# Sixteen expert tiles planned from the first six pairs' routing, and the result sums of pairs two to seven moved to POOL

### Which function is being tuned?

```python
x = x + attention(layernorm(x))
x = x + ffn(layernorm(x))
x = x + state_space(layernorm(x))
x = x + ffn(layernorm(x))

def ffn(x, router_w, router_b, W1, b1, W2, b2):       # 8 experts, the 2 best of each token, D_FF = 512
    logits = jnp.einsum('bsd,de->bse', x, router_w) + router_b
    topk_scores, topk_idx = jax.lax.top_k(logits, 2)
    topk_gates = jax.nn.softmax(topk_scores, axis=-1)
    combine = sum over k of topk_gates[k] * one_hot(topk_idx[k], 8)
    for each expert e:
        h = relu(x @ W1[e] + b1[e])
        out = out + (h @ W2[e] + b2[e]) * combine[..., e]
```

### Which lines change?

The plan of an expert pass is made in two parts. The early plan uses the counts after six of the eight pairs: it rounds each expert's count down to full tiles, and takes the first sixteen of these. It needs the scatters of pairs zero to five alone. The late plan (the other 23 tiles, counts rounded up, less what was taken) is worked out in five pieces that stand between tiles: in the first pass the pieces follow tiles two to six, in the second tiles zero to four. In the first pass the last pair's logits, marks, gates and slots also stand between the first tiles. POOL scatters the last pair between its stores of results, SyncE writes all the tails between its loads, and the filler ahead of the expert tiles is gone, as are the two fillers of four products at the end of the attention; those at the end of the space stage stay. The weights of the first tiles are copied ahead, and the maps for the space stage are prepared within the last attention pair. Both transposes of tiles share one bank. In the space stage POOL does the twelve additions that bring the results of pairs two to seven into x, which VectorE did before.

```diff
+SCATTER_AT = 2, 0
+PLAN_AT = 2, 0
...
+EARLY = 16
+EARLY_GROUPS = EARLY // GROUP - 1
...
 def tensor_late(pe, m, s, loads):
     pe.wait_ge(loads.late, 16 * LATE)
-    pe.wait_ge(s.x1, NPAIR)
-    pe.transpose(m.bank[2][:, 0:E * FB], m.b1_rows[0:E * FB, :], m.c["ident"][0:E * FB, 0:E * FB])
+    pe.wait_ge(s.x1, NPAIR - 1)
+    pe.transpose(m.bank[1][:, 256:256 + E * FB], m.b1_rows[0:E * FB, :], m.c["ident"][0:E * FB, 0:E * FB])
     pe.wait_ge(s.late_act, 1)
     pe.transpose(m.bank[0][:, 0:128], m.b_in[:], m.c["ident"])
     pe.transpose(m.bank[0][:, 128:256], m.w_out[:], m.c["ident"]).then_inc(s.late_pe, 1)
...
+    def early_counts(self, dve, upto):
+        nc, m = self.nc, self.m
+        dve.wait_ge(self.s.moved, upto.k + 1)
+        self.own(dve, nc.vector.tensor_tensor(self.count[:], m.next_slot[:], m.c["base"], ALU.subtract))
+    def rounded(self, dve, shift):
+        v = self.nc.vector
+        self.own(dve, v.tensor_scalar(self.tiles[:], self.count[:], 1.0 / P, shift, ALU.mult, ALU.add))
+        self.own(dve, v.tensor_scalar(self.tiles[:], self.tiles[:], ROUND, None, ALU.add))
+        self.own(dve, v.tensor_scalar(self.tiles[:], self.tiles[:], -ROUND, None, ALU.add))
...
+    def early_plan(self, dve):
+        v, m = self.nc.vector, self.m
+        self.rounded(dve, 0.5 / P - 0.5)
+        self.own(dve, v.tensor_tensor_scan(self.tiles_to[:], m.c["ones"][:, 0:E], self.tiles[:], 0.0, ALU.mult, ALU.add))
+        self.own(dve, v.tensor_tensor(self.tiles[:], self.tiles_to[:], self.tiles[:], ALU.subtract))
+        self.own(dve, v.tensor_scalar(self.untaken[:], self.tiles_to[:], float(EARLY), None, ALU.min))
+        self.own(dve, v.scalar_tensor_tensor(self.untaken[:], self.tiles[:], float(EARLY), self.untaken[:],
+                                             ALU.min, ALU.subtract))
+        self.own(dve, v.scalar_tensor_tensor(self.first[:], self.tiles[:], -float(P), m.c["base"], ALU.mult, ALU.add))
+        self.owners(dve, 0, EARLY)
+        self.first_rows(dve, 0, EARLY)
+        v.tensor_copy(m.plan[:, 0:EARLY], self.row[:, 0:EARLY])
+        self.digit_sums(dve, 0, EARLY)
+        self.digits_out(0, EARLY_GROUPS)
+    def late_counts(self, dve, last):
+        v, m, s = self.nc.vector, self.m, self.s
         dve.wait_ge(s.moved, last.k + 1)
-        nc.vector.tensor_copy(m.plan[:, NTILE + NGROUP:], m.next_slot[:]).then_inc(s.tails_at, 1)
-        own(nc.vector.tensor_tensor(self.count[:], m.next_slot[:], m.c["base"], ALU.subtract))
...
-        nc.vector.scalar_tensor_tensor(m.plan[:, NTILE:NTILE + NGROUP], self.three[:, 1:], float(E ** GROUP),
-                                       self.four[:, 0:NGROUP], ALU.mult, ALU.add).then_inc(s.planned, 1)
+        v.tensor_copy(m.plan[:, NTILE + NGROUP:], m.next_slot[:]).then_inc(s.tails_at, 1)
+        self.own(dve, v.tensor_tensor(self.count[:], m.next_slot[:], m.c["base"], ALU.subtract))
+        self.rounded(dve, 0.5 - 0.5 / P)
...
+    def early_planned(self, eng, last):
+        eng.wait_ge(self.s.planned, 2 * ((last.k + 1) // NPAIR) - 1)
...
+    def tail(self, eng, e, last, rows_out):
         eng.wait_ge(self.s.tails_at, (last.k + 1) // NPAIR)
-        for e in range(half, E, 2):
-            row = eng.value_load(self.m.plan[0:1, NTILE + NGROUP + e:NTILE + NGROUP + e + 1], min_val=e * REGION,
-                                 max_val=e * REGION + B * T)
-            eng.dma_start(rows_out[bass.ds(row, P), :], self.m.zero[:, e, :]).then_inc(self.s.tails_out, 16)
+        row = eng.value_load(self.m.plan[0:1, NTILE + NGROUP + e:NTILE + NGROUP + e + 1], min_val=e * REGION,
+                             max_val=e * REGION + B * T)
+        eng.dma_start(rows_out[bass.ds(row, P), :], self.m.zero[:, e, :]).then_inc(self.s.tails_out, 16)
 def attention_and_route(ctx, nc, m, a, dram, z, loads, su, r):
...
+            if is_last(n):
+                tensor_late(pe, m, s, loads)
...
         over_pairs(body)
+        tensor_late_products(pe, m, s)
         r.tensor_ranks(pe, LAST.step(-1))
         o_transposed(LAST)
+        pe.wait_ge(s.late_act, 5)
         project_out(LAST)
-        tensor_late(pe, m, s, loads)
-        keep_busy(pe, m, e_ps, 4)
-        r.tensor_transposed(pe, LAST)
-        r.tensor_logits(pe, LAST)
-        keep_busy(pe, m, e_ps, 4)
-        r.tensor_ranks(pe, LAST)
-        tensor_late_products(pe, m, s)
...
+            if is_last(n):
+                r.early_counts(dve, n.step(-2))
+                r.vector_slots(dve, n.step(-2))
+                r.early_plan(dve)
             mask_b(n)
...
         r.vector_place(dve, LAST.step(-1))
+        first_weights(dve, LAST)
         residual(LAST)
         r.vector_norm(dve, LAST, s.x1)
         r.vector_normed(dve, LAST)
-        r.vector_choose(dve, LAST)
-        r.vector_place(dve, LAST)
-        r.vector_plan(dve, LAST)
-    def scalar(act):
...
+            if is_last(n):
+                scalar_late_maps(nc, act, m, s, loads)
...
+            if is_last(n):
+                scalar_late_copies(nc, act, m, s)
+                first_weights(act, LAST)
...
+        for q in range(EARLY_GROUPS):
+            group(q)
+        if planned:
+            planned()
+        with eng.Fori(EARLY_GROUPS, LASTQ) as q:
...
+                if isinstance(q, int) and EARLY_GROUPS - 2 <= q < EARLY_GROUPS:
+                    r.tail(sp, (q - EARLY_GROUPS + 2) * GROUP + j, last, rows_in)
+        r.early_planned(sp, last)
+        r.rows_there(sp, last.step(-2))
+        for j in range(GROUP):
+            load(j, 0, j)
+        for q in range(EARLY_GROUPS):
+            group(q)
         r.planned(sp, last)
         r.rows_there(sp, last)
-        for j in range(GROUP):
-            load(j, 0, j)
-        group(0)
-        with sp.Fori(1, LASTQ - 1) as q:
+        r.tails_there(sp, last)
...
+                if is_tile(q, j, SCATTER_AT[turn]):
+                    r.gpsimd_scatter(pool, last, rows_in)
...
-        keep_busy(pe, m, m.bank[4], (28, 34)[turn])
-        pe.wait_ge(late.late_act, 5)
+                if turn == 0 and is_tile(q, j, 0):
+                    r.tensor_logits(pe, last)
+                if turn == 0 and is_tile(q, j, 1):
+                    r.tensor_ranks(pe, last)
         transposed(NTILE * turn, 0, 0)
         hidden(NTILE * turn, 0)
         transposed(NTILE * turn + 1, 0, 1)
+        if turn == 0:
+            r.tensor_transposed(pe, last)
         over_groups(pe, group)
...
+    def vector_first(dve, last):
+        dve.wait_ge(loads.late, 16 * LATE)
+        r.early_planned(dve, last)
+        owner = experts_of(dve, 0)
+        for t in range(2):
+            second_weights(dve, t, owner[t])
...
                 result(t, q, j, owner[j])
+                if isinstance(q, int):
+                    route_after(q * GROUP + j)
                 if not ends(q, j + 2):
                     weights(j + 2, owner[j + 2])
                     hidden(t + 2, j + 2, owner[j + 2])
+                if turn == 0 and is_tile(q, j, 0):
+                    r.vector_gates(dve, last)
+        def route_after(t):
+            if turn == 0 and t == 0:
+                r.vector_logits(dve, last)
+                r.vector_marks(dve, last)
+            if turn == 0 and t == 1:
+                r.vector_place(dve, last)
+            at = t - PLAN_AT[turn]
+            if at == 0:
+                r.late_counts(dve, last)
+            if at == 1:
+                r.late_owners(dve)
+            if at == 2:
+                r.late_firsts(dve)
+            if at == 3:
+                r.late_rows(dve)
+            if at == 4:
+                r.late_digits(dve)
...
+    def scalar_first(act, last):
+        r.early_planned(act, last)
+        owner = experts_of(act, 0)
+        for t in range(3):
+            first_weights(act, t, owner[t])
...
+        x_transposed(NTILE * turn, 0)
+        if turn == 0:
+            r.scalar_norm(act, last)
         hidden(NTILE * turn, 0, owner[0])
-        over_groups(act, group)
+        x_transposed(NTILE * turn + 1, 1)
+        if turn == 0:
+            r.scalar_transposed(act, last)
+        over_groups(act, group, lambda: r.planned(act, last))
...
+    def pool_sums(pool, n):
+        first, second = (m.results[:, choice, bass.ds(n.n * 2, 2), :] for choice in range(2))
+        nc.gpsimd.tensor_tensor(second, first, second, ALU.add).then_inc(s.pool_sums, 1)
+    def pool_sum_into_x(pool, n):
+        second = m.results[:, 1, bass.ds(n.n * 2, 2), :]
+        pool.wait_ge(s.pool_sums, 2 * (n.n - 2) + 1)
+        x = m.x[:, bass.ds(n.n * 2 * D, 2 * D)]
+        nc.gpsimd.tensor_tensor(x, second.rearrange("p u d -> p (u d)"), x, ALU.add).then_inc(s.pool_sums, 1)
...
-            if n.n + 2 < NPAIR:
-                sums_of_results(dve, n.step(2))
...
-            if n.n + 2 < NPAIR:
-                sum_into_x(dve, n.step(2))
...
+            if is_last(n):
+                r.early_counts(dve, chosen)
...
         r.vector_place(dve, LAST2.step(-1))
```

(89 more changed lines are left out.)

132 lines of the change are left out of this document (73 added, 59 removed).

### What did one profiled run look like?

How to read it: one execution, slowest core, us unless ns; L and a number is a source line. 1 busy time by engine, 2 the same in 40 slices (tenths; PEclk the granted TensorE clock), 3 DMA queues, 4 the chain that set the end, 5 groups by cost and what they waited for, 6 DMA issues and landing times.

```text
span 489.6 us, 13103 instructions
## 1 busy us (share of the span) xinstructions
PE 421.3 (86%) x3593; PEld 364.7 (74%) x3593; DVE 353.0 (72%) x1509; ACT 247.3 (51%) x696; POOL 180.9 (37%) x235
## 2 busy tenths in 40 slices
PE   0499899999999978999999999678778999999940
PEld 0186677877878757789999998466666889999940
DVE  3447888887888874446989884779884548988844
ACT  1457284563745632207777761555542057777720
POOL 4699500311303112333445452005456314545530
PEclk9979999999999997599999999876776999999995
DMA  7990000000000000032222214101011212222218
GB/s 167 274 208 2 1 1 2 23 7 18 23 1 24 7 18 18 29 77 62 67 74 69 71 52 133 59 1 39 28 43 47 67 50 73 70 65 76 59 49 241
DMA packets 41052, 29.33 MB, mean 60 GB/s; under 512 B 5936, under 2 KB 37456, under 8 KB 41008
## 3 DMA queue, kind: packets, MB, share of 16 engines
q1 hardware_dynamic: 30336, 16.66, 13.3%
q0 software_dynamic: 4544, 9.38, 5.6%
q10 hardware_dynamic: 6128, 2.76, 2.1%
HBM read 16.23 MB, written 12.55 MB: 59 GB/s over the span
## 4 chain that ended last, share of the span: by engine, by line
PE 76%; DVE 10%; ACT 5%; issue 4%; DMA 4%; DVEq 0%; ACTq 0%; POOL 0%; POOLq 0%
PE banks L1595 14%; PE banks L1605 13%; PE banks L431 12%; PE banks L981 3%; PE banks L897 3%; PE banks L973 2%; PE banks L1014 2%; PE banks L1024 2%; DMA x_rows<-in_L_attn_a_x_dram 2%; PE banks L1587 2%; PE banks L915 2%; PE banks L1004 2%; PE banks L933 2%; PE banks L922 2%; PE banks L965 1%
## 5 line engine op out<-in xcount | busy, mean ns | idle before, releaser
L743 POOL DMA_INDIRECT expert_inputs<-ro_rows,ro_slots x64 | 62.4, 976 | 184.0 <-DVE ro_slots L737 169.4
L1574 POOL DMA_INDIRECT expert_results<-ex_y,ex_to x78 | 75.4, 967 | 96.2 <-DVE ex_y L1652 85.1
L1595 PE MATMUL banks<-ex_x_t,ex_w_of_tile 128*128 128x128 f32 x624 | 82.9, 276 | 1.4 <-ACT ex_x_t L1683 1.4
L1605 PE MATMUL banks<-ex_w_of_tile,ex_h 128*128 128x128 f32 x624 | 82.8, 276 | 0.9 <-DVE ex_h L1633 0.9
L1595 PEld LDWEIGHTS banks<-ex_x_t,ex_w_of_tile 128*128 128x128 f32 x624 | 75.9, 192 | 2.4 <-ACT ex_x_t L1683 2.4
L1605 PEld LDWEIGHTS banks<-ex_w_of_tile,ex_h 128*128 128x128 f32 x624 | 75.8, 192 | 1.5 <-issue 1.2
L431 PE MATMUL banks<-const 128*128 128x256 f32 x260 | 67.5, 413 | 0.0
L431 PEld LDWEIGHTS banks<-const 128*128 128x128 f32 x260 | 52.2, 208 | 7.2 <-issue 0.2
L1687 ACT COPY ex_w_of_tile<-w 128x512 f32 x78 | 48.2, 619 | 15.5 <-DVE plan L792 15.5
L1633 DVE TENSOR_SCALAR ex_h<-banks,b 128x128 f32<-128x128 f32 x156 | 46.9, 340 | 4.3 <-PE banks L1595 4.2
L1695 ACT ACTIVATE ex_h<-banks,b 128x128 f32<-128x128 f32 x156 | 48.3, 360 | 2.3 <-PE banks L1595 2.3
(11 more groups left out here) (260 smaller groups left out, 831.0 us busy)
## 6 DMA issues: line engine op xcount, KB each, us to landing
ex_x_in<-expert_inputs SPq DMA_DIRECT2D x78, 65.0 KB
w<-in_L_ffn_W_dram SPq DMA_DIRECT2D x1, 2048.0 KB, 9.7
w<-in_L_ffn_W_dram SPq DMA_DIRECT2D x8, 256.0 KB, 7.2
results<-expert_results SPq DMA_DIRECT2D x6, 256.0 KB, 4.3
expert_results<-ex_y,ex_to POOLq DMA_INDIRECT x78
expert_inputs<-zero_rows SPq DMA_DIRECT2D x2, 520.0 KB, 9.0
expert_inputs<-ro_rows,ro_slots POOLq DMA_INDIRECT x64, 2.4
results<-expert_results SPq DMA_DIRECT2D x2, 512.0 KB, 5.8
```

Source lines behind the costliest of these rows:

```text
L743: self.nc.gpsimd.indirect_dma_start(rows_out[:, :], bass.IndirectOffsetOnAxis(ap=self.slots[n.k % SETS][:, 2 * u + k:2 * u + k + 1], axis= ...
L1574: nc.gpsimd.indirect_dma_start(rows_out[:, :], bass.IndirectOffsetOnAxis(ap=to[j][:], axis=0), y[j][:], None).then_inc(stored[j], 16)
L1595: mm = pe.matmul(h_ps[j % 2][f // 2][:, P * (f % 2):P * (f % 2) + P], w1[j % GROUP][:, P * f:P * f + P], x_t[j % 2][:], start=True, stop=True)
L1605: mm = pe.matmul(y_ps[j % 2][:, 0:D], h[j % 2][:, f, :], w2[j][:, D * f:D * f + D], start=(f == 0), stop=(f == FB - 1))
```

### What were the times without the change?

| What | Value |
|---|---|
| Device time, median of 3 | 491.69 us |
| The profiled execution's own time | 491.54 us |
| Its span in the profile | 489.6 us |
| Busy: TensorE, VectorE, ScalarE, POOL | 421.3, 353.0, 247.3, 180.9 us |
| Filler products (L431), 260 with a mean of 413 ns | 67.5 us |
| First expert pass: first full tile's hidden products begin | 220.17 us |
| Second expert pass: the plan's last step; SyncE's first load of a tile; first hidden product | 387.12; 391.42; 395.68 us |
| Second pass: the scatter of the last pair ends its issue; that of pair six | 387.05; 373.1 us |
| Granted TensorE clock: 200 to 210, 350 to 380, 380 to 470 us | 0.70, 0.72, 1.00 |

### What did the forecast say?

Bound by serial routing between a stage's last residual and its first tile; net savings of 12 us (first pass), 9 us (second pass) and 1.5 us (space stage) sum to 22.5 us, giving 469.2 us, 8 times in 10 between 462 and 479.

### Did it help?

New time over old: 0.973, so faster.

The changed kernel takes 480.0 us (median of 4 runs, 477.69 to 480.74) against 492.9 us for the kernel before in the same comparison: a ratio of 0.973, with a 95% interval of 0.968 to 0.978. It is 13 us faster where 22.5 us were forecast, and it lies just outside the range of 462 to 479 us. The profiled execution took 479.66 us and its span is 477.8 us, 11.8 us less than the 489.6 us of before.

What follows compares the result with a forecast made beforehand.

Steps and rivals of the forecast that it cites:

- The head of pass one: First pass, before the second tile: its hidden products begin near 202.3 us instead of 221.79, 19.5 us saved.
- What routing and late plan give back in pass one: First pass, between tiles: 6.5 of about 8.5 us VectorE work come back, 1 us more for slower first products.
- the argument by busy shares: Steady first pass: VectorE busy 70.17 of 90 us, TensorE 88.92, so only about 2 us of added work is hidden.
- The head of pass two: Second pass, before the first tile: hidden products begin near 382.5 us instead of 395.68, 13 us saved.
- What pass two gives back: Second pass, after its early start: the late plan gives back about 4 us, leaving net 9 us.
- The space stage: Space stage: two additions a pair (about 0.75 us) leave VectorE; 1.5 us saved for the six pairs.
- The other side: Both passes: starved tiles keep the clock low, 64 us added, about 533 us; slower by over 1%: 0.03.
- The milder form: Expert tiles: a weaker slowdown from starved tiles at the low clock, a few microseconds, inside the range.

### Why was the prediction wrong in size, and right in direction?

The main cause of the measured outcome is that the expert tiles no longer wait for the last pairs' routing. The first result products come 19.4 us earlier in pass one (203.5 us instead of 222.9) and, counted from the space stage's last residual, 10.8 us earlier in pass two (17.3 us instead of 28.1). The early tiles alone, with the additions left on VectorE, gave the ratio 0.973 of the whole change; the additions on POOL alone, in the kernel before, gave 0.9995. Against the 30.2 us saved stand 14.6 us by which the passes got longer (71.8 to 79.9 us, and 71.6 to 78.1 us), 2.3 us in the profiled space stage, 1.2 us at the fetch of the results and 0.3 us at the end, which leaves the 11.8 us between the spans. The forecast was 22.5 us. Of the 10.7 us missing, 4.9 us are what pass two gives back beyond the forecast, 3.8 us the space stage (2.3 us lost where 1.5 us were to be saved), 1.5 us the fetch and the end, and 0.6 us pass one; the heads of the two passes came out within 0.2 us of the forecast.

**The head of pass one (19.5 us saved): right.** The early plan went into VectorE's idle time before the last masking. It was estimated at 5.2 us and took 5.1 us with its counts and slots (185.27 to 190.38). The masking began 1.0 us later (189.25 to 190.29) and the last residual came 1.8 us later (196.4 to 198.2), near the 2 us forecast. The second tile's hidden products began 20.0 us earlier and the first result came 19.4 us earlier.

**What routing and late plan give back in pass one (7.5 us, one of it for the clock): nearly right.** It measured 8.1 us. The cause given was VectorE, and the trace agrees: at the upper clock TensorE waits 0.58 to 1.16 us in five tiles in a row for VectorE's activations. What was loose was the argument by busy shares. VectorE was busy for 18.3 of the 22 us of the slow tiles, yet cutting 1.3 us of busy time from a copy there changed the pass by 0.4 us. A copy of 0.43 us that nothing waits for, added behind each of the five pieces of the plan, cost 0.5 us in all; three waited steps of 0.17 us behind each piece cost 3.6 us in the same five steps. What costs time is the series in VectorE's queue: each dependent step of the plan is waited for, and the register operations for the next weights begin only after that.

**The head of pass two (13 us saved): right.** From the last residual to the first hidden products it took 12.1 us instead of 25.3, 13.2 us less. Of the working, the named terms (slots ready at 373.1 us, 4 us for the plan, 4 us for a load) add up to 381.1 us and not to the 382.5 us used; 1.4 us in it have no name. The plan took 4.3 us (365.11 to 369.42), and from its end to the first hidden products it was 5.1 us, against the 4 us of the load, so most of the unnamed part was needed.

**What pass two gives back (4 us): this step failed.** It measured 8.9 us: 2.4 us from the first hidden products to the first result (5.2 us instead of 2.8), and 6.5 us in the pass. The late plan was sized about right: the steps after the first give back 4.1 us (the first seven steps sum to 19.1 us instead of 13.4, of which the first alone is 3.63 instead of 1.97). The omission was mostly what comes before that (2.4 and 1.7 us), beside 0.7 us spread over the later tiles. The prediction had charged a slow start to pass one and none to pass two, where the filler before the tiles is gone too. The granted clock averaged 0.53 from 374 to 384 us, its lower level nearly throughout, and the first two tiles' hidden products took 2.08 us each, where they took 1.16 us before. Of the 4.1 us up to the second result, TensorE's longer wait for ScalarE is 0.5 us (0.82 instead of 0.35), and about 3.6 us are its own products at the lower clock. Not all of that can be won back: with four more filler products in the gap before, the lower clock lasted 3.4 us instead of 10.2, the first hidden products took 1.17 us and the first two delays shrank by 2.2 us, but the next tiles lost 0.9 us of that again. What the last 3.4 us at the lower clock cost is not resolved by the runs.

**The space stage (1.5 us saved): not borne out, and a cost was left out.** No saving was measured. With the early tiles, the additions on POOL or on VectorE gave the same ratio (0.973). In the kernel before, moving them alone gave a ratio of 0.9995, with an interval of 0.996 to 1.003 that is too wide to exclude 1.5 us. The reading of the chain was right that the additions hardly lie on it later. What was missed is that POOL's twelve additions, in one row at the start, slow VectorE's own work down: its sum of two SBUF tiles took 0.93 us instead of 0.42, its two scans 1.63 us instead of 0.85, its products with the two tables 0.77 and 0.94 us instead of 0.42, and the step from the second to the third pair 7.84 us instead of 5.96. With the additions back on VectorE it was 5.97 us. Products whose one input lies in a PSUM bank kept their 0.42 us beside a running addition. The Trainium skill ("SBUF — State Buffer", section "Who interferes with whom") says that a VectorE instruction with two SBUF inputs contends with a POOL instruction that reads SBUF, and that one with at most one, outside VectorE's two-port modes, doesn't; this trace agrees, with 0.93 us for the one and 0.42 us for the other. The remaining length of the stage varies with the stretches of lower clock: over five profiles with POOL's additions and early tiles (the changed kernel and four variants that don't touch this stage ahead of its last ranks) it was 66.2 to 70.0 us, with the early tiles and the additions on VectorE 67.3 us, and in the kernel before 67.7 us. The 2.3 us of the profiled pair are therefore not all the change's.

**Not foreseen: 1.2 us at the fetch.** From the last result to the first addition it took 9.1 us instead of 8.0, and 9.1 to 9.9 us in every variant with early tiles, against 8.2 us in the kernel before with POOL's additions. The last store was issued at 287.26 us and the load followed at 289.66, 2.4 us later, against 1.4 us before (298.38 to 299.78). Why that store lands later was not tested.

**The other side (slower because starved tiles keep the clock low for some sixteen tiles of each pass):** it did not happen. The granted clock was 1.00 again from 383.5 us on in pass two and from 206.0 us on in pass one, though TensorE waited for VectorE in the tiles behind. The milder form, a few microseconds, did happen at the head of pass two and was in no term of the sum.

### What carries over to other kernels?

When work is moved from a gap into a busy pipeline, count the chain of the engine's queue, not its busy share: here a small dependent step cost the pipeline 0.21 to 0.24 us, more than its 0.17 us of busy time, and an independent copy of 0.43 us in an idle gap cost about 0.1 us. Charge every head that loses its filler with the lower clock for the first tiles, in each pass in which it occurs; in pass two it was about 3.6 us of TensorE's time. And before elementwise work goes to POOL, look at what VectorE does in that moment; with two SBUF inputs on both sides the gain can be gone at once.

### What did the runs show of the hardware that was not expected?

- VectorE's in-order queue exposes register work after a wait: 0.30 us of idle time stood between the last waited step and the next copy with a computed address, in the changed kernel and with the copy shortened. An independent copy of 0.43 us fitted into it, moving the next instruction by 0.08 us.
- Two small VectorE steps of which the second doesn't wait start 0.07 us apart (212.46 and 212.53 us); when it waits for the first, they start 0.20 us apart (213.05 and 213.25 us).
- Three kinds of VectorE operation ran at about half speed beside POOL's additions: the sum of two SBUF tiles (0.93 instead of 0.42 us), the scan (0.82 instead of 0.42 us) and the products with a table (0.77 and 0.94 instead of 0.42 us).
